# Norm kernel with three 1x1 convolutions: new places for the first loads, the residual loads and the gate's sums, and the variance row read out of PSUM by ScalarE

### What does this kernel compute?

```python
h = einsum('bhwc,oc->bhwo', gn(x), W1) + b1
h = gelu(layernorm(h, g1, beta1))
h = einsum('bhwc,oc->bhwo', h, W2) + b2
h = gelu(layernorm(h, g2, beta2))
x = x + einsum('bhwc,oc->bhwo', h, W3) + b3
y = gn(x)
gate = hardsigmoid(einsum('bc,oc->bo', y.mean((2, 3)), LW) + Lb)
out = x + y * gate
```

### What was edited?

The variance row (`ln_var`) moves from VectorE to ScalarE: an activation with scale 1/C and a bias of EPS_LN from SBUF. W1 is loaded ahead of x, turned and centred ahead of the statistics of the first image, and the sums of job 0 follow in another order. In the steady part the residual of a pair's first image is loaded at step 5 of job 3 and not at step 2, that of the second at step 4 of job 4 and not at step 2, and the next x one step later; the gate's row sums (`squeeze`) of the image before stand behind the addition of step 6, and `square_sum(n, 1)` and `square(n, 2)` stand behind other work of step 7. One turn of W2 blocks is one plane later. What is computed stays the same.

```diff
...
 W2_TURN = {(0, 7, 1): (0, 1), (1, 1, 0): (2, 3), (1, 3, 2): (4, 5), (1, 4, 1): (6, 7), (1, 5, 1): (8, 9),
-           (1, 6, 1): (10, 11)}
+           (1, 6, 2): (10, 11)}
 W2_TAKE = {(0, 7): (0, 1), (1, 1): (2, 3), (1, 3): (4, 5), (1, 4): (6, 7), (1, 6): (10, 11)}
...
         wmean = scal[:, 72:88]
+        eps_ln = scal[:, 88:89]
...
+            sp.dma_start(rows(W1_RAW), W1.rearrange("(p t) c -> p t c", p=P)).then_inc(raw_loaded, 16)
             load_x(0)
-            sp.dma_start(rows(W1_RAW), W1.rearrange("(p t) c -> p t c", p=P)).then_inc(raw_loaded, 16)
             load_x(1)
...
                         load_chunk(32 * (q + 1) + {1: 0, 6: 1, 7: 2, 8: 3}[k])
-                    if (r, k) == (3, 2):
+                    if (r, k) == (3, 5):
                         load_residual(2 * q)
-                    if (r, k) == (4, 2):
+                    if (r, k) == (4, 4):
                         load_residual(2 * q + 1)
-                    if (r, k) == (4, 4) and nxt:
+                    if (r, k) == (4, 5) and nxt:
                         load_x(2 * q + 2)
...
-            pe.wait_ge(const_ready, 7)
-            gx_sum(0, 0)
-            gx_sum(0, 1)
+            pe.wait_ge(const_ready, 8)
             for m in range(2):
...
                 mm.then_inc(wt_ready, 1)
+            gx_sum(0, 0)
+            gx_sum(0, 1)
             for n in range(JOBS):
...
                 nc.scalar.activation(a_hi[:, m % OPS], operand(n, j), ACT.Copy).then_inc(hi_ready, 1)
+
+            def ln_var(n, tile):
+                act.wait_ge(ln_made, 2 * fasts(n) + tile + 1)
+                wait(act, rstd_ready, 2 * fasts(n) + tile - 1)
+                wait(act, norm_ready, 4 * fasts(n))
+                if role(n) == 0 and n > 0:
+                    act.wait_ge(z_ready, 6 * (image_of(n) - 1) + 4)
+                nc.scalar.activation(bc[0:1, tile, :], small[0:1, :], ACT.Identity, bias=eps_ln[0:1, :],
+                                     scale=1.0 / C).then_inc(ln_read, 1)
...
                         copy_out(n, 0)
+                        if late:
+                            ln_var(n - 1, 0)
                         high(n, 3)
...
                     if k == 3:
+                        if late:
+                            ln_var(n - 1, 1)
                         high(n, 4)
...
                         high(n + 1, 1)
-                        square(n, 2)
                         if late:
...
                             prep(1, 2)
+                        square(n, 2)
+                        if n == 0:
                             prep(1, 3)
...
                             square(n - 1, 3)
+                    if r == 4 and k in (2, 3):
+                        ln_var(n - 1, k - 2)
                     if k == 3:
...
                 act.dma_start(vec[:, n, :], v.rearrange("(p t) -> p t", p=P)).then_inc(vec_loaded, 16)
-            prep(0, 0)
-            high(0, 0)
             for tc in range(HALF + 1):
...
                 take_row(tc)
+            high_w1(1)
+            prep(0, 0)
+            high(0, 0)
             high(0, 1)
-            high_w1(1)
             for n in range(JOBS):
...
             nc.gpsimd.memset(mhalf, -0.5).then_inc(const_ready, 1)
+            nc.gpsimd.memset(eps_ln, EPS_LN).then_inc(const_ready, 1)
             nc.gpsimd.memset(ones[:], 1.0).then_inc(const_ready, 1)
...
             nc.gpsimd.memset(gmean[:], 1.0 / PPG).then_inc(const_ready, 1)
-            pool.wait_ge(const_ready, 4)
+            pool.wait_ge(const_ready, 5)
             nc.gpsimd.affine_select(out=ident[:], in_=ident[:], compare_op=ALU.not_equal, fill=1.0, base=0,
...
-            def ln_var(n, tile):
-                dve.wait_ge(ln_made, 2 * fasts(n) + tile + 1)
-                wait(dve, rstd_ready, 2 * fasts(n) + tile - 1)
-                nc.vector.tensor_scalar(bc[0:1, tile, :], small[0:1, :], 1.0 / C, EPS_LN, ALU.mult, ALU.add) \
-                    .then_inc(ln_read, 1)
-
             def normalise(n, i):
...
                 wait(dve, s_made, no)
+                dve.wait_ge(wcent_ready, T)
                 if dst == "S4":
...
                 t_sum(n, 2)
-                s_sum1(0, "S1", "W21", "W22", ALU.add)
-                s_sum1(1, "S2", "S1", "W11", ALU.subtract)
+                low_w1(2)
                 low(n, 2)
-                low_w1(2)
+                s_sum1(2, "S3", "W11", "W21", ALU.subtract)
                 t_sum(n, 3)
-                s_sum1(2, "S3", "W11", "W21", ALU.subtract)
+                low_w1(3)
+                low(n, 3)
+                s_sum1(3, "S4", "W12", "S2", ALU.subtract)
                 add(n, 0)
-                low(n, 3)
-                low_w1(3)
-                s_sum1(3, "S4", "W12", "S2", ALU.subtract)
                 low_w1(4)
...
                 t_sum(n, 4)
-                for i in range(4):
-                    x_stats_here(1, i)
-                gn_mean_x(1)
+                x_stats_here(1, 0)
                 low(n, 5)
                 low_w1(5)
-                gn_spread(0, 1)
+                x_stats_here(1, 1)
+                x_stats_here(1, 2)
                 low(n, 6)
                 low_w1(6)
+                x_stats_here(1, 3)
+                gn_mean_x(1)
+                add(n, 1)
+                gn_spread(0, 1)
+                square_sum(n, 0)
                 gn_var(0, 1)
-                add(n, 1)
                 gn_shift(1)
-                square_sum(n, 0)
                 add(n, 2)
...
                         if late:
-                            ln_var(n - 1, 0)
                             square_sum(n - 1, 3)
...
                             squeeze_input(prev)
-                        if late:
-                            ln_var(n - 1, 1)
                         low(n, 4)
...
                             normalise(n - 1, 2)
-                        if r == 0:
-                            squeeze(prev, 0, 3)
                     if k == 6:
...
                         if r == 0:
-                            squeeze(prev, 3, 4)
+                            squeeze(prev, 0, 3)
                     if k == 7:
-                        square_sum(n, 1)
                         add(n, 2)
...
                             t_sum(n + 1, 1)
+                        square_sum(n, 1)
                         if r == 0:
-                            squeeze(prev, 4, 5)
+                            squeeze(prev, 3, 5)
                     weights(n, k)
...
                         if r == 4:
-                            ln_var(n - 1, 0)
                             square_sum(n - 1, 3)
...
                     if k == 3:
-                        if r == 4:
-                            ln_var(n - 1, 1)
-                        else:
+                        if r == 5:
                             gn_var(1, im)
...
-            for i in range(4):
-                x_stats_here(0, i)
-            gn_mean_x(0)
-            gn_spread(0, 0)
-            gn_var(0, 0)
-            gn_shift(0)
-            for i in range(1, 4):
-                prep0(i)
             dve.wait_ge(vec_loaded, 8 * 16)
...
                 nc.vector.reduce_sum(wmean[:, 8 + m:9 + m], bias[m], AX.X).then_inc(bstep, 1)
-            low(0, 0)
             for m in range(2):
...
             centre1(0)
+            x_stats_here(0, 0)
+            centre1(1)
+            centre1(2)
+            x_stats_here(0, 1)
+            centre1(3)
+            low_w1(0)
+            centre1(4)
+            x_stats_here(0, 2)
+            centre1(5)
+            s_sum1(0, "S1", "W21", "W22", ALU.add)
+            x_stats_here(0, 3)
+            gn_mean_x(0)
+            low_w1(1)
+            gn_spread(0, 0)
+            gn_var(0, 0)
+            s_sum1(1, "S2", "S1", "W11", ALU.subtract)
+            gn_shift(0)
+            for i in range(1, 4):
+                prep0(i)
+            low(0, 0)
             t_sum(0, 1)
-            for tc in range(1, HALF):
-                centre1(tc)
-            low_w1(0)
-            for tc in range(HALF, T):
-                centre1(tc)
             low(0, 1)
-            low_w1(1)
             job_first()
...
```

### What does the profiler show before the change?

One profiled execution on the slowest core, in us unless ns is written; L12 is line 12 of the kernel. 1 busy time (PEld: TensorE's weight loads), 2 busy tenths in 40 slices (PEclk: granted clock), 3 DMA queues, 4 the chain that ended last, 5 costly groups with the idle time before them and its releaser, 6 DMA issues.

```text
span 2490.5 us, 26298 instructions
## 1 busy us (share of the span) xinstructions
PE 2318.8 (93%) x9876; PEld 1835.8 (74%) x9876; DVE 1893.8 (76%) x2272; ACT 1338.7 (54%) x1416; POOL 95.8 (4%) x107
## 2 busy tenths in 40 slices
PE   5889999999999899999999999999999989999995
PEld 4666787777877677776887778777787767777684
DVE  7876777877778777786868868787777777778765
ACT  4665535764367624675346744476535764367621
POOL 0000000000000000000000000000000000000000
PEclk9999999999999999999999999999999999999998
DMA  6678747765567647666486564867747775667543
GB/s 249 233 266 269 246 159 267 235 237 207 202 252 251 217 164 272 237 233 221 156 294 248 200 219 162 320 210 235 248 161 265 223 249 191 213 252 255 194 129 114
DMA packets 175086, 557.55 MB, mean 224 GB/s; under 512 B 32496, under 2 KB 40944, under 8 KB 141680
## 3 DMA queue, kind: packets, MB, share of 16 engines
q1 hardware_dynamic: 149808, 508.65, 58.2%
q10 hardware_dynamic: 25152, 47.21, 5.6%
HBM read 483.94 MB, written 71.74 MB: 223 GB/s over the span
## 4 chain that ended last, share of the span: by engine, by line
issue 46%; PE 30%; DVE 11%; DMA 9%; POOL 2%; ACT 2%; SPq 0%; POOLq 0%; ACTq 0%; DVEq 0%
PE products L657 10%; PE products L659 9%; PE products L660 9%; DMA r_dram<-scal 4%; DMA xs<-in_x 3%; POOL scal L949 2%; DVE grp L1046 2%; DVE a_lo L981 2%; DMA bc<-r_dram 2%; DVE grp L1007 1%; DVE grp L1060 1%; DVE ystat L1069 1%; DVE grp L1016 1%; PE small L571 1%; ACT a_hi L727 1%
## 5 line engine op out<-in xcount | busy, mean ns | idle before, releaser
L657 PE MATMUL products<-a_hi,wr 128*128 128x512 f32 x3168 | 1264.7, 399 | 82.1 <-DVE grp L1016 47.2
L659 PE MATMUL products<-a_hi,wr 128*128 128x512 f32 x3168 | 1245.7, 393 | 0.0
L660 PE MATMUL products<-a_lo,wr 128*128 128x512 f32 x3168 | 1244.3, 393 | 0.0
L657 PEld LDWEIGHTS products<-a_hi,wr 128*128 128x128 f32 x3168 | 602.5, 190 | 279.5 <-issue 145.6
L727 ACT ACTIVATE a_hi<-grp 128x1536 fp32r<-128x1536 f32 x288 | 427.2, 1485 | 564.6 <-PE products L660 347.2
L660 PEld LDWEIGHTS products<-a_lo,wr 128*128 128x128 f32 x3168 | 601.5, 190 | 128.7
L659 PEld LDWEIGHTS products<-a_hi,wr 128*128 128x128 f32 x3168 | 602.6, 190 | 119.6
L981 DVE TENSOR_TENSOR a_lo<-grp,a_hi 128x1536 fp32r<-128x1536 f32 x288 | 504.6, 1752 | 204.4 <-ACT a_hi L727 197.2
L734 ACT ACTIVATE grp<-grp,vec 128x512 f32<-128x512 f32 x384 | 284.2, 804 | 282.8 <-DVE grp L1046 282.8
L1046 DVE TENSOR_TENSOR grp<-grp,bc 128x1536 f32<-128x1536 f32 x128 | 220.9, 1752 | 147.0 <-DMA bc<-r_dram 147.0
L717 ACT ACTIVATE sq<-grp 128x1536 f32<-128x1536 f32 x128 | 190.0, 1484 | 167.2 <-DVE grp L1016 141.2
(11 more groups left out here) (99 smaller groups left out, 542.0 us busy)
## 6 DMA issues: line engine op xcount, KB each, us to landing
wr<-w_dram SPq DMA_DIRECT2D x249, 1152.0 KB, 8.1
grp<-in_x SPq DMA_DIRECT2D x64, 768.0 KB, 8.7
grp<-in_x SPq DMA_DIRECT2D x32, 1536.0 KB, 10.6
out<-grp ACTq DMA_DIRECT2D x60, 768.0 KB, 6.8
xs<-in_x SPq DMA_DIRECT2D x42, 512.0 KB, 8.7
bc<-r_dram SPq DMA_DIRECT2D x64, 256.0 KB, 5.1
xs<-in_L_conv_W SPq DMA_DIRECT2D x35, 384.0 KB, 14.4
sq<-in_L_conv_W SPq DMA_DIRECT2D x32, 384.0 KB, 3.9
```

Of the source, the lines that this page charges most:

```text
L657: nc.tensor.matmul(acc, hi, a_hi[:, a, c, :], start=(fresh and c == 0), stop=False, skip_group_check=True)
L659: nc.tensor.matmul(acc, lo, a_hi[:, a, c, :], start=False, stop=False, skip_group_check=True)
L660: mm = nc.tensor.matmul(acc, hi, a_lo[:, a, c, :], start=False, stop=(c == HALF - 1), skip_group_check=True)
```

### How long did it take before?

| | before |
|---|---|
| median of three runs | 2483.26 us (2482.05 to 2484.79) |
| profiled execution, own time | 2492.29 us |
| its span | 2490.5 us |
| TensorE busy | 2318.8 us (93%) |
| VectorE busy | 1893.8 us (76%) |
| ScalarE busy | 1338.7 us (54%) |
| mean granted clock of TensorE | 0.98 |
| DMA: moved, mean rate | 557.55 MB, 224 GB/s |
| variance row to SBUF, VectorE L1040 | 64 of 1x512, median 672 ns |

### Faster or slower?

Change in run time: -2.9%.

The changed kernel takes 2412.36 us (median of four runs, 2410.73 to 2415.33) against 2483.95 us (median of four, 2482.05 to 2484.79): a ratio of 0.9714, interval 0.9697 to 0.9731, so 71.6 us less. Its profiled execution took 2410.85 us with a span of 2409.1 us.

The account below looks back on a forecast made before the run. TensorE, busy 93% of the span, was taken as the bound, so only its waits and their clock cost could be won. Terms: 36 + 27 + 7 - 5 = 65 us less, giving 2418 us, range 2390 to 2458.

Parts of the forecast that it names:

- new waits: No place named: waits that the change itself would bring, about 5 us set against the gains.
- residual and x loads later: Jobs 3 and 4: residual load issued three steps later, off the variance chain; 2.1 + 1.3 us in 8 pairs, 27 us.
- gate's row sums behind the addition: Step 5 of a pair's first job: 4.6 us of waiting and about 0.6 us of clock, in 7 pairs, 36 us.
- variance row on ScalarE: Variance row goes from loaded VectorE to ScalarE, which has room; shortens the spread row's chain, no term of its own.
- new start: Kernel start, W1 loaded and turned while x arrives: 4 us less there, 3 us less of later W2 waits.
- The way to the slower side: VectorE waits for x behind the second residual, 10 us in 7 pairs, half the gain won: 2520 us; slower 0.06.

### Why the direction and the total were right, and the terms were not

The kernel went from 2483.95 to 2412.36 us, and the prediction said 2418 us. The main cause is the place of the residual and x loads: with only those moved, the kernel before takes 2430.33 us, 54.1 us less. Four parts, done or undone one by one, and the new waits that the prediction set against them:

| part | forecast | measured |
|---|---|---|
| residual and x loads later | 27 us less | 54.1 us less |
| gate's row sums behind the addition | 36 us less | 24.5 us less |
| variance row on ScalarE | no term | 8.7 us less |
| new start | 7 us less | 11.5 us more |
| new waits | 5 us more | within the rows above |

They add up to 75.8 us less against 71.6 us measured. The 4 us between are interaction, noise, or the order of the square sums and the later W2 turn, which were not tried by themselves. The forecast was near by luck: the loads and the variance row gave 27.1 and 8.7 us more than it had, the sums and the start 11.5 and 18.5 us less.

**The loads: right mechanism, half the size.** The chain that makes the spread row (turn, power, store to DRAM, spread) has two DMAs of 2 KB in it. In the kernel before, 3 MB of residual were issued between them, and from the turn's issue to the spread's issue 14.9 us went by; with only the loads moved it is 6.8 us. The step that failed was to price the wait in one stretch of 10 us (1445 to 1455 us): 2.1 us idle and 1.3 us of clock. VectorE, 10.7 us late, is late for the next addition too, and TensorE waits a second time behind the end of that stretch:

```profile
1449.01 0.48 PE L657 MATMUL products<-a_hi,wr 128*128 128x512 f32 x1 [2.13 <-ACT grp L704]
...
1458.33 0.47 PE L657 MATMUL products<-a_hi,wr 128*128 128x512 f32 x1 [1.31 <-DVE grp L1016]
```

In the pairs 3 to 6 the first wait is 2.1 to 2.7 us and the second 1.3 or 2.9 us. Job 3 of these four pairs before, then of one pair after (stretch, its length, busy time of TensorE, weight load, VectorE, ScalarE and GpSimd, granted clock, DMA share, GB/s):

```profile
821.10:873.00 51.90, 46.62 (x185) 36.07 (x186) 34.91 (x28) 31.32 (x36) 2.01 (x2) 0.93 0.65 228
1120.70:1173.00 52.30, 46.63 (x192) 36.23 (x193) 34.94 (x29) 31.35 (x36) 2.02 (x2) 0.97 0.65 229
1420.00:1471.60 51.60, 47.91 (x194) 36.46 (x195) 34.91 (x28) 31.26 (x36) 2.01 (x2) 0.97 0.65 232
1716.70:1768.40 51.70, 47.94 (x194) 36.45 (x195) 34.89 (x29) 31.30 (x36) 2.01 (x2) 0.97 0.68 232
```

```profile
1379.60:1422.10 42.50, 42.50 (x184) 33.86 (x183) 33.92 (x27) 32.06 (x38) 2.98 (x2) 1.00 0.79 268
```

TensorE was idle for 4.6 us of the job in the mean of the four, and the clock of 0.96 cost about 2.1 us more (0.04 of 51.9 us): 6.7 us a pair, where the prediction had 3.4 us. Jobs 3 and 4 together took 105.2 us and take 97.6 us; with the loads alone moved, 98.1 us, 7.1 us less, which times 8 pairs is 57 us and so about the 54.1 us measured. The profiled executions say the same of the whole kernel: with the loads alone moved, TensorE's idle time falls by 41.1 us (171.7 to 130.6) and its busy time, for the same matmuls, by 18.7 us (2318.8 to 2300.1).

**The order in the queue, or the bytes.** The prediction said that the load goes "into the queue ahead of the chain". In the kernel before, it stands directly ahead of the 2 KB store, which took 11.8 us. With the residual issued at its old step but by ScalarE into another queue, 4.1 us ahead of the chain, the kernel gained 29.7 us: the turn ran beside the residual and took 6.4 us instead of 2.0 us, and the store came when the residual was through and took 1.4 us. So another queue does not take a small transfer out of the way of the load; how much of the 29.7 us is the queue and how much the earlier issue stays open.

**The sums: right mechanism, too large.** VectorE waited 5.79 us for the means of the gate with the addition for TensorE queued behind. With the sums put behind that addition and nothing else changed, the kernel took 2459.9 us, 24.5 us less, and job 0 was 3.2 us shorter. In the pair that was read, VectorE's wait fell from 5.79 to 0.98 us and TensorE's from 4.6 us to none. The step that failed was to take this pair for all: the forecast set 4.6 us of wait and 0.6 us of clock in each of 7 pairs, and 4.6 us was the longest such wait. By pair they were 4.6, 3.6, 2.7, 4.6, 2.5, 4.6 and 2.8 us, 25.3 us in all and not 32 us. The pair that was read and the one behind it:

```profile
1312.39 0.47 PE L657 MATMUL products<-a_hi,wr 128*128 128x512 f32 x1 [4.56 <-DVE grp L1016]
...
1609.51 0.54 PE L657 MATMUL products<-a_hi,wr 128*128 128x512 f32 x1 [2.47 <-DVE grp L1016]
```

And a new wait came of it: TensorE's wait for the sum of squares went from 19.5 to 27.2 us with the sums alone moved (29.0 us in the changed kernel). That is the kind of wait for which the prediction had set 5 us without naming a place.

**The variance row: a term left out.** Alone it took 8.7 us off the kernel (2475.71 us). VectorE has 64 rows of 0.67 us less and no waits for them (33.8 us before), and the waits for the spread row fell from 147.0 to 117.4 us. It is not the main cause: the longest such wait stayed at 11.3 us (11.7 before), since the residual was still in front. Which of the two, the lighter VectorE or the shorter chain, gave the 8.7 us was not tried.

**The start: wrong sign.** The prediction had the products begin 4 us earlier with W1 loaded first, and 3 us less of later waits for W2; no row stood behind either number. The products begin at 44.23 us instead of 33.29 us, TensorE's wait for weights that come back from DRAM is 6.6 us instead of 4.7 us (6.6 us with the old start too), and with the old start the changed kernel takes 2400.83 us, 11.5 us less. Two things were overlooked. VectorE's first call is now the mean of the bias vectors, and those small loads land late; all of the turn of W1 stands behind it:

```profile
15.52 0.22 DVE L1424 TENSOR_REDUCE scal<-vec 128x1 f32<-128x6 f32 x2 [15.52 <-DMA vec<-in_L_conv_b]
```

And the statistics of the first image, which VectorE used to do from 5.75 to 15 us while the other loads came in, now begin at 20.29 us and share it with the centring. With the bias means put behind the turn of W1 the first product came at 38.66 us, so 5.6 us of the delay are the first of the two; the other 5.4 us are put down to the second by the rows alone, and that kernel's 2408.54 us are too near the changed kernel's time to show a gain. The clock adds to it: TensorE did next to nothing between 25 and 44 us, and its granted clock from 25 to 50 us was 0.59, against 0.93 with the old start (the changed kernel first, then the old start, same columns):

```profile
25.00:50.00 25.00, 6.89 (x20) 5.58 (x21) 22.55 (x33) 7.70 (x9) 1.61 (x1) 0.59 0.24 99
```

```profile
25.00:50.00 25.00, 22.68 (x100) 19.48 (x99) 22.43 (x28) 16.24 (x23) 0.00 (x0) 0.93 0.36 147
```

**The way to the slower side.** It was that the second residual, now directly ahead of the next image, would make VectorE wait for x. VectorE waits for x in both kernels, in job 5, and no longer than before (whole span, before, then after):

```profile
DVE xstat L1077 <- DMA xs<-in_x: 31.5, 7, 5.6
```

```profile
DVE xstat L1089 <- DMA xs<-in_x: 29.6, 7, 5.6
```

In job 4 of the changed kernel the statistics of the next image begin at once behind the low part. Job 4 by itself is 1.6 us longer, but by where the jobs are parted, as job 3 is 9.3 us shorter: the stretch of job 4 holds 239 matmuls of the trace in the mean and held 232.

### What carries over to other kernels?

A bulk load that has slack should not be issued in the middle of a chain of small transfers that someone waits for; move it in time. Here that gave 54.1 us, and another queue, with the load issued a little earlier, 29.7 us. To price a late engine, take the length of the whole stage against a stage without the delay, not the first stretch of idle time, and do it in every pair: the one that catches the eye can be the worst. In a start, look at what the engine that sets it does while the loads come in: an order that leaves it idle until a small load lands may cost more than it saves.

### What did the runs show of the hardware?

GpSimd's power of 128x4 took 1188 ns in the mean before and 1848 ns after. With the residual loads in ScalarE's queue, a single one took 4.02 us where others take 1.01 us. The store behind the long one was issued at 1409.33 us, right at its end (1409.30 us), so this is no error of the profile alone. VectorE had begun an operation with two inputs in SBUF at 1405.02 us, 0.26 us ahead of it, and another behind that:

```profile
1405.02 1.74 DVE L988 TENSOR_TENSOR a_lo<-grp,a_hi 128x1536 fp32r<-128x1536 f32 x1
1406.69 1.74 DVE L1014 TENSOR_TENSOR grp<-grp 128x1536 f32<-128x1536 f32 x1
```

The short one of the kernel before, at 1426.06 us, began at the end of VectorE's operation and 0.14 us ahead of the next:

```profile
1426.20 1.76 DVE L981 TENSOR_TENSOR a_lo<-grp,a_hi 128x1536 fp32r<-128x1536 f32 x1
```

So in these two cases the step was long where VectorE had begun first, and short where GpSimd had. The Trainium skill, on the page "SBUF — State Buffer", section "Who interferes with whom", says that a VectorE instruction with two SBUF inputs contends with a GpSimd instruction that reads SBUF, and that the order of issue decides who blocks. The long step agrees. The short one agrees in that GpSimd was not held up; VectorE's operation beside it took its usual 1.76 us, so it does not show VectorE blocked. Over all 64 powers of a kernel: of those that began while VectorE was in an operation with two inputs in SBUF there were 16 before, 36 with the variance row alone moved and 51 after, with means of 1508, 1991 and 1999 ns; the others had means of 1082, 1007 and 1256 ns. So the earlier variance row puts more of GpSimd's steps inside such work. The cost stays hidden here: TensorE's idle time fell all the same.
